# A vision tower on one core: W1 of the second experts held still in TensorE and 192 split as 128 and 64, with loads and clearing of the stages ahead moved

## Chip, cores and metric

The kernel runs on one core of a Trainium2 chip. The metric is the device time of one execution in microseconds; three runs of the kernel before gave 815.78, 816.93 and 819.45.

## What is computed

`reference(x, ...)` takes 128 images of 3 x 64 x 64 and returns 2048 tokens of width 192 (128 images of 16 tokens; 16 tiles of 128 tokens here). In short:

```
h = patches(x) @ (proj_weight @ pinv) + bias                      # tokens, 2048 x 192
h = h + attention0(layernorm(h))    # 12 heads of 16, relative positions
h = h + experts0(layernorm(h))      # 8 experts of 128, gated, top 2, and a shared one
h = h + attention1(layernorm(h))    # fake-quantised to 8 bits, scales per tensor
z = layernorm(h)
w, idx = softmax over the top 2 of (z @ Wr)                       # of 8 experts
h = h + sum over the two of w * (relu(z @ W1[e] + b1[e]) @ W2[e] + b2[e])   # 192 -> 768 -> 192
```

All of the last line is in 32-bit floats. Attention1's operands are small whole numbers in bf16.

## The kernel before

The program is a row of blocks, one for each stage; all engines end a block before the next one begins. In a block each engine has its own list of instructions, written out by `unrolled(n, stages)` (L103): in step s it issues, in the order of the list, `stage(s - lag)` for each pair (stage, lag). Semaphores tie the lists together, and an engine does its own instructions in order.

The first attention comes first, with its `project` of 128 moving columns at L505. Then, from 246 to 401 us, the first experts (L889 to L1084): `up` holds weights still and moves 512 tokens, 192 rows as 128 (L919) and then twice 64 on the two halves of the array's rows (L923), into two banks; `down` is L932.

**The second attention's projections** (block from L1108, 404 to 441 us). ScalarE first issues five loads of W2 (L1095 by L1179), then per tile `lift` (L1184), and VectorE `lower` (L1115), TensorE `turn` (L1155), ScalarE `copy_x` (L1191) follow. POOL only takes the maximum over the partitions at the end (L1146).

**Scores** (L1242, to 480 us). Eight pairs of tiles. ScalarE rounds keys and queries; the queries are spread by two activations (L1349). POOL stores the rounded values in memory (L1256), and SP loads the first two pairs' back as blocks on a diagonal (`load_v16`, L1237: six DMAs for a pair, L1239) into places that are zero elsewhere.

**Weighted values** (L1364, to 514 us). VectorE divides and rounds (`divide`, L1375, L1381), TensorE turns (L1416), ScalarE spreads (`keep_p`, two activations, L1444), TensorE multiplies (`attend`, L1429), ScalarE keeps (L1448), VectorE takes the maxima (L874, L1391, L1393). POOL clears the places of pairs 2 to 7 (L1402), and SP loads each after it is cleared. Then POOL adds the bias to h, tile by tile (L1404), and takes the maximum over the partitions (L1406).

**Output projection and routing** (L1476). ScalarE issues the last three loads of W2 and copies a matrix of ones' sums (`iota16`, L1778); SP issues W1 in eight loads (L1838) and b1. Per tile: `lift`, `lower`, `turn_o`, `keep_ot`, `project` (L1648), VectorE's `residual` (L1489) with mean and variance, a square root for four tiles at once (`deviation`, L1768), `norm` (L1501), and TensorE's `turn_x` (L1656) and `gate` (L1666) for the eight scores. VectorE ranks four tiles at a time (`order`). SP stores h (`sums_of`) and the normalised rows (`x_rows`, 192 values and 8 weights a row) as they come. When all scores are there, VectorE and TensorE work out a table: 39 tiles of 128 rows, each tile of one expert.

**Second experts** (same block, from L1603). POOL gathers a tile's rows (L1822, eight tiles ahead) and scatter-adds its result into `sums_of` (L1829), each after the one before has landed. Per tile TensorE does

- `turn_hot` (L1700): two transposes of the rows, copied by ScalarE's `copy_hot` (L1788) to `xsT`
- `up` (L1712): four matmuls with `xsT` held still and W1 moving, 384 columns each, 96 rows and then 97 (the last row adds the bias), into banks 0 and 1; ScalarE and VectorE each take the relu of a half (L1794, L1607)
- `turn_h` (L1724): six transposes of the hidden values; ScalarE and VectorE copy a half each (`keep`, L1799, L1613)
- `down` (L1735): six matmuls of 192 columns; VectorE adds b2 (`output`, L1619), ScalarE weighs (`weigh`, L1806).

TensorE's order is

```
unrolled(SLOT_TILES, [(down, 4), (turn_h, 3), (up, 2), (turn_hot, 1)])
```

A matmul of 32-bit floats shows as two records, a weight load with each; a transpose as one. At the end SP stores the sums (L1862).

## Time and profile before

| what | value |
|---|---|
| median of three runs | 816.93 us |
| the profiled execution's own time | 818.06 us |
| its span, first to last instruction | 816.4 us |
| TensorE busy | 651.1 us (80%), granted clock 0.83 on average |
| VectorE, ScalarE, POOL busy | 392.4, 255.5, 180.5 us |
| share of the chain that ended last: L1712, L1735, L1724 | 13%, 9%, 3% |
| relu and copy of 384 columns, ScalarE (L1794, L1799) | 491 ns each |

The profile is one execution of the program. Busy times are sums over the span; idle time of an engine that isn't the bound costs nothing. Where an engine waited, the row says in brackets how long, and what ended the wait. The granted clock is given as a share of 2.4 GHz: 0.50 is 1.2 GHz.

### The profile page before, as it was taken

To read this page: it belongs to the slowest core of one execution; us is meant where nothing else is said; L and a number is where in the kernel's file an instruction comes from. 1 tells how busy PE (TensorE), PEld (TensorE's weight loads), DVE (VectorE), ACT (ScalarE), POOL (GpSimd) and SP (SyncE) were. 2 spreads that over 40 slices of the span, in tenths; PEclk is the share of its full clock that TensorE was granted. 3 is DMA by queue.
4 is the path that set the end of the run, shared out by engine and by line. 5 is a ranking of instruction groups with operands and counts; after the bars stand their busy time and mean duration, and the time that the engine had idled before them with its cause. 6 is when DMAs were issued, how large, how long until landed. Compare 5 with 4: busy or idle time off the path is not lost. (4 is left out here: it accounts for less than half of the span.)

```text
span 816.4 us, 13712 instructions
## 1 busy us (share of the span) xinstructions
PE 651.1 (80%) x4550; PEld 483.9 (59%) x4550; DVE 392.4 (48%) x973; ACT 255.5 (31%) x578; POOL 180.5 (22%) x193
## 2 busy tenths in 40 slices
PE   6699997959988999999374223484599999999991
PEld 6689996947744555555232112263377777777770
DVE  0256662259655664746558983576422222222220
ACT  0133333227520111111187923431023333333330
POOL 3012211030030000000002555000325444544432
PEclk9799997559969999999755555555599999999997
DMA  9732222153001000000120214783112222222213
GB/s 284 138 102 85 86 58 30 68 99 50 2 0 30 0 1 2 0 1 0 59 87 9 34 15 24 199 237 91 36 20 36 36 41 41 35 36 41 40 20 92
DMA packets 84032, 46.24 MB, mean 57 GB/s; under 512 B 59389, under 2 KB 77582, under 8 KB 83942
## 3 DMA queue, kind: packets, MB, share of 16 engines
q1 hardware_dynamic: 69426, 28.24, 15.0%
q0 software_dynamic: 10048, 10.23, 7.7%
q10 hardware_dynamic: 4500, 7.00, 2.9%
q8 instruction: 35, 0.57, 0.3%
q14 instruction: 23, 0.19, 0.1%
HBM read 34.24 MB, written 12.75 MB: 58 GB/s over the span
## 5 line engine op out<-in xcount | busy, mean ns | idle before, releaser
L1712 PE MATMUL bank<-qks,big 96*128 (+1 forms) x312 | 110.1, 495 | 0.9 <-ACT big L1788 0.6
L1829 POOL DMA_INDIRECT sums_of<-xn,token_i x39 | 61.7, 1583 | 116.5 <-ACT xn L1806 113.8
L1735 PE MATMUL bank<-weights,big 128*128 x468 | 82.6, 326 | 0.8 <-ACT big L1799 0.8
L1016 DVE SCALAR_TENSOR_TENSOR h<-bank,comb,h 128x192 f32<-128x192 f32 x144 | 50.2, 410 | 59.1 <-PE bank L932 59.1
L1712 PEld LDWEIGHTS bank<-qks,big 96*128 96x128 f32 (+1 forms) x312 | 57.1, 193 | 34.0 <-issue 3.4
L1735 PEld LDWEIGHTS bank<-weights,big 128*128 128x128 f32 x468 | 75.1, 190 | 1.3 <-issue 1.0
L919 PE MATMUL bank<-xnT,weights 128*128 128x512 f32 x144 | 70.4, 612 | 0.5 <-PEq L621 0.5
L932 PEld LDWEIGHTS bank<-weights,qks 128*128 128x128 f32 x288 | 46.7, 192 | 30.5 <-issue 16.3
L1607 DVE TENSOR_SCALAR big<-bank 128x384 f32<-128x384 f32 x39 | 21.8, 558 | 87.8 <-PE bank L1712 87.8
L960 ACT ACTIVATE qks<-bank 128x512 f32<-128x512 f32 x36 | 21.5, 598 | 133.9 <-PE bank L923 130.2
L932 PE MATMUL bank<-weights,qks 128*128 128x192 f32 x288 | 57.5, 343 | 4.2 <-DVE qks L1007 3.5
L1822 POOL DMA_INDIRECT xnT<-x_rows,token_i x39 | 38.6, 989 | 75.5 <-DVE token_i L1601 64.0
L1619 DVE TENSOR_TENSOR big<-bank,xload 128x192 f32<-128x192 f32 x39 | 13.9, 358 | 68.2 <-PE bank L1735 68.2
L1799 ACT ACTIVATE big<-bank 128x384 f32<-128x384 f32 x39 | 19.1, 491 | 73.4 <-PE bank L1724 73.4
L474 POOL DMA_DIRECT2D v_scratch<-vt x32 | 19.4, 607 | 101.4 <-DVE vt L575 101.3
L923 PE MATMUL bank<-xnT,weights 64*128 64x512 f32 x144 | 41.2, 650 | 0.0
L919 PEld LDWEIGHTS bank<-xnT,weights 128*128 128x128 f32 x144 | 27.1, 197 | 20.6 <-issue 20.6
L494 PE MATMUL bank<-wtok,xload 128*128 128x192 f32 x192 | 36.3, 343 | 3.1 <-PEq L358 3.1
L494 PEld LDWEIGHTS bank<-wtok,xload 128*128 128x128 f32 x192 | 34.1, 203 | 3.3 <-issue 3.3
L1788 ACT ACTIVATE big<-bank 96x256 f32<-96x256 f32 x39 | 14.8, 380 | 58.4 <-PE bank L1700 58.4
L1724 PE MATMUL bank<-ident,big 128*128 128x128 f32 x234 | 32.2, 273 | 0.0
L1326 PE MATMUL bank<-weights,apart 96*32 96x96 bf16 x256 | 6.7, 278 | 29.9 <-DVE weights L1297 29.9
(284 smaller groups left out, 1141.7 us busy)
## 6 DMA issues: line engine op xcount, KB each, us to landing
xload<-in_x SPq DMA_DIRECT2D x16, 384.0 KB, 3.1
weights<-in_L_ffn_W ACTq DMA_DIRECT2D x8, 576.0 KB, 6.9
qks<-in_L_ffn_W SPq DMA_DIRECT2D x8, 576.0 KB
big<-in_L_tok_proj_weight SPq DMA_DIRECT2D x4, 576.0 KB, 8.1
v_scratch<-vt POOLq DMA_DIRECT2D x32, 48.0 KB, 2.1
pos_scratch<-big SPq DMA_DIRECT2D x8, 192.0 KB, 1.9
xload<-pos_scratch SPq DMA_DIRECT2D x8, 192.0 KB, 2.6
sums_of<-h SPq DMA_DIRECT2D x4, 384.0 KB, 8.0
```

The source lines that it names most:

```text
L494: mm = nc.tensor.matmul(bank[u][:, 0:E], xload[:, u, k * P:(k + 1) * P], wtok[:, k, :], start=(k == 0), stop=(k == KC - 1))
L919: nc.tensor.matmul(bank[2 * (e % 3) + w][:, :], w13a[:, w, e, :], xnT_p[:, w, cols], start=True, stop=False)
L923: mm = nc.tensor.matmul(bank[2 * (e % 3) + w][:, :], w13b[rows, e, :], xnT_p[rows, 1 - w, cols], start=False, stop=True)
L932: mm = nc.tensor.matmul(bank[6 + k // 2][:, (k % 2) * E:(k % 2 + 1) * E], hidden0[:, e % 3, k * P:(k + 1) * P], w2[:, e, :], start=True, s ...
L960: nc.scalar.activation(silu0[:, e % 3, :], bank[2 * (e % 3)][:, :], ACT.Silu)\
L1016: nc.vector.scalar_tensor_tensor(tile, bank[6 + k // 2][:, (k % 2) * E:(k % 2 + 1) * E], comb[:, ds(blk * TPB + k, 1), e:e + 1].rearrange( ...
L1607: nc.vector.tensor_scalar(hidden[:, u, FH:FF], bank[1][:, 0:FH], 0.0, None, ALU.max)\
L1712: mm = nc.tensor.matmul(bank[half][:, 0:FH], xsT[0:rows, u, c, :], w1_all[0:rows, ds(expert, 1), c, half * FH:(half + 1) * FH] .rearrange( ...
L1724: mm = nc.tensor.transpose(bank[2 + half][:, c * P:(c + 1) * P], hidden[:, t % 2, at:at + P], ident[:, :])
L1735: mm = nc.tensor.matmul(bank[6 + u][:, 0:E], hiddenT[:, u, c * P:(c + 1) * P], w2_all[:, ds(expert, 1), c, :].rearrange("p a n -> p (a n)" ...
L1822: pool.indirect_dma_start(out=xs[:, t % XS, :], out_offset=None, in_=x_rows, in_offset=bass.IndirectOffsetOnAxis(ap=token_i[:, t:t + 1], a ...
L1829: pool.indirect_dma_start(out=sums_of, out_offset=bass.IndirectOffsetOnAxis(ap=token_i[:, t:t + 1], axis=0), in_=xn[:, t % 2, :], in_offse ...
```

## The change

In the second experts W1 is now held still, so the hidden values come out turned and the six transposes go. 192 rows are taken as 128 and 64: W1 lies as `w1a` (the 128) and `w1b` (the 64, for columns 0 to 383 on partitions 0 to 63 and for 384 to 767 on 64 to 127), and the gathered row holds 256 values, the last 64 twice. In each step VectorE and ScalarE first copy the expert's W1 to `w1_now` (two buffers), from where TensorE loads it; b1 becomes the bias of the relus. The steps' order on every engine is changed. Of the stages ahead: places for seven pairs' values are cleared by POOL in the projections' block and loaded during the scores; POOL's additions of the bias to h go there too; W1 is loaded in the weighted values' block, W2 at the head of the last; b1 in the first experts; the two spreading activations become one; the square root is taken per tile, and the gates' lag falls from 11 to 7.

```diff
-        w1_all = qks[0:EH + 1, :].rearrange("p (e c f) -> p e c f", e=NE1, c=2)
+        w1a = qks[:, 0:NE1 * FF].rearrange("p (e f) -> p e f", e=NE1)
+        w1b = qks[:, NE1 * FF:NE1 * 3 * FF // 2].rearrange("p (e f) -> p e f", e=NE1)
+        w1_now = qks[:, NE1 * 3 * FF // 2:(NE1 + 2) * 3 * FF // 2].rearrange("p (u f) -> p u f", u=2)
+        b1c = sb("b1c", [P, NE1, FC])
         w2_all = weights[:, 0:NE1 * FC * E].rearrange("p (e c n) -> p e c n", e=NE1, c=FC)
-        hidden = big[:, 0:2 * FF].rearrange("p (u f) -> p u f", u=2)
         hiddenT = big[:, 2 * FF:4 * FF].rearrange("p (u f) -> p u f", u=2)
         y_sum = big[:, 4 * FF:4 * FF + 2 * E].rearrange("p (u e) -> p u e", u=2)
         y_out = big[:, 4 * FF + 2 * E + 4 * P:4 * FF + 4 * E + 4 * P].rearrange("p (u e) -> p u e", u=2)
         XS = 8
-        xs = xnT[:, 0:XS * (E + NE1)].rearrange("p (u e) -> p u e", u=XS)
-        xsT = big[0:EH + 1, 4 * FF + 2 * E:4 * FF + 2 * E + 4 * P].rearrange("p (u c t) -> p u c t", u=2, c=2)
+        xs = xnT[:, 0:XS * (2 * P + NE1)].rearrange("p (u e) -> p u e", u=XS)
+        xsT = big[:, 4 * FF + 2 * E:4 * FF + 2 * E + 4 * P].rearrange("p (u c t) -> p u c t", u=2, c=2)
...
-        x_rows = nc.dram_tensor("x_rows", [T + P, E + NE1], F32, kind="Internal").ap()
+        x_rows = nc.dram_tensor("x_rows", [T + P, 2 * P + NE1], F32, kind="Internal").ap()
...
+                for e in range(NE1):
+                    sp.dma_start(b1c[:, e, :], a["L1_ffn_b1"][0, e, :].rearrange("(c p) -> p c", p=P),
+                                 allow_slow_non_contiguous=True).then_inc(b1_loaded, 16)
 
...
+        SLOT16 = 2 * 2 * IPT * EH // 2
+        places16 = [vbd[:, n, :, :, :].rearrange("p g b k -> p (g b k)") for n in range(2)] + [
+            weights[0:EH, n * SLOT16:(n + 1) * SLOT16] for n in range((W13 + W2) // SLOT16)] + [
+            xnT[0:EH, 2 * T - SLOT16:2 * T]]
+        PLACES = len(places16)
+        v_slots16 = [place.bitcast(BF16).rearrange("p (b k) -> p b k", k=EH) for place in places16]
...
+                for place16 in places16[2:]:
+                    nc.gpsimd.memset(place16, 0.0)
+                for t in range(NT):
+                    nc.gpsimd.tensor_tensor(h[:, t, :], h[:, t, :], bproj[:, :], ALU.add)
...
-                load_w2(act, range(EARLY_W2))
...
-                for n in range(2):
-                    sp.wait_ge(v_stored16[n], 64)
+                for n in range(PLACES):
+                    sp.wait_ge(v_stored16[n % 2], 64 * (n // 2 + 1))
                     load_v16(sp, n)
...
+                nc.tensor.matmul(bank[7][:, 0:P], ones16[:, :], upper16[:, :], start=True, stop=True).then_inc(counted, 1)
...
-                    for w, dest in enumerate(spread16(n)):
-                        nc.scalar.activation(dest, images[:, :, w, :], ACT.Identity, bias=rounding[0:EH, 1:2])\
-                            .then_inc(q5, 1)
+                    nc.scalar.activation(spread16(n), images, ACT.Identity, bias=rounding[0:EH, 1:2]).then_inc(q5, 1)
 
...
+                for n in range(PLACES, PAIRS):
+                    sp.wait_ge(o_ps6, n - PLACES + 1)
                     load_v16(sp, n)
+                w1_in = a["L1_ffn_W1"].rearrange("e r f -> r e f")
+                rest = w1_in[EH - REST1:EH, :, FF:2 * FF]
+                for dest, src in ((w1a[0:EH, :, :], w1_in[:, :, 0:FF]), (w1a[EH:P, :, :], w1_in[0:P - EH, :, FF:2 * FF]),
+                                  (w1b[0:REST1, :, :], rest[:, :, 0:FH]), (w1b[REST1:P, :, :], rest[:, :, FH:FF])):
+                    sp.dma_start(dest, src).then_inc(w1_loaded, 16)
 
...
-                for n in range(2, PAIRS):
-                    nc.gpsimd.memset(places16[n], 0.0).then_inc(v_zero, 1)
-                for t in range(NT):
-                    nc.gpsimd.tensor_tensor(h[:, t, :], h[:, t, :], bproj[:, :], ALU.add).then_inc(h_biased, 1)
...
-                    for w, dest in enumerate(spread16(n)):
-                        nc.scalar.activation(dest, images[:, :, w, :], ACT.Copy).then_inc(pt6, 1)
+                    nc.scalar.activation(spread16(n), images, ACT.Copy).then_inc(pt6, 1)
 
...
-                    if t % GROUP == 0:
-                        dve.wait_ge(sdev7, t // GROUP + 1)
-                        nc.vector.reciprocal(sdevs[:, 1, t:t + GROUP], sdevs[:, 0, t:t + GROUP]).then_inc(inv7, 1)
-                        dve.wait_ge(inv7, t // GROUP + 1)
+                    dve.wait_ge(sdev7, t + 1)
+                    nc.vector.reciprocal(sdevs[:, 1, t:t + 1], sdevs[:, 0, t:t + 1]).then_inc(inv7, 1)
+                    dve.wait_ge(inv7, t + 1)
...
-                unrolled(NT, [(keep_gate, 12), (order, 12), (norm, 9), (residual, 3), (lower, 0)])
+                unrolled(NT, [(keep_gate, 8), (order, 8), (norm, 5), (residual, 3), (lower, 0)])
...
+                def stage_w(t):
+                    expert = expert_of(dve, t)
+                    wait(dve, up9, 2 * t - 2)
+                    nc.vector.tensor_copy(w1_now[:, t % 2, 0:FF], w1a[:, ds(expert, 1), :].rearrange("p a f -> p (a f)"))\
+                        .then_inc(wd9, 1)
+
                 def relu(t):
                     u = t % 2
+                    expert = expert_of(dve, t)
                     dve.wait_ge(up9, 2 * t + 2)
-                    wait(dve, turn9, 2 * t - 2)
-                    nc.vector.tensor_scalar(hidden[:, u, FH:FF], bank[1][:, 0:FH], 0.0, None, ALU.max)\
-                        .then_inc(rd9, 1)
-
-                def keep(t):
-                    dve.wait_ge(turn9, 2 * t + 2)
                     wait(dve, y9, t - 1)
-                    nc.vector.tensor_copy(hiddenT[:, t % 2, FH:FF], bank[3][:, 0:FH]).then_inc(td9, 1)
+                    for c in range(FC // 2):
+                        nc.vector.tensor_scalar(
+                            hiddenT[:, u, FH + c * P:FH + (c + 1) * P], bank[2 * u + 1][:, c * P:(c + 1) * P],
+                            b1c[:, ds(expert, 1), FC // 2 + c:FC // 2 + c + 1].rearrange("p a c -> p (a c)"), 0.0,
+                            ALU.add, ALU.max).then_inc(rd9, 1)
 
...
-                unrolled(SLOT_TILES, [(output, 4), (keep, 3), (relu, 2)])
+                unrolled(SLOT_TILES, [(stage_w, 1), (relu, 2), (output, 3)])
 
...
-                unrolled(NT, [(gate, 11), (turn_x, 10), (project, 3), (turn_o, 1)])
+                unrolled(NT, [(gate, 7), (turn_x, 6), (project, 3), (turn_o, 1)])
...
-                    for c in range(2):
-                        mm = nc.tensor.transpose(bank[4 + u][0:EH, c * P:(c + 1) * P],
-                                                 xs[:, t % XS, c * EH:(c + 1) * EH], ident[:, :])
+                    nc.tensor.transpose(bank[4 + u][:, 0:P], xs[:, t % XS, 0:P], ident[:, :])
+                    mm = nc.tensor.transpose(bank[4 + u][:, P:2 * P],
+                                             xs[:, t % XS, P:2 * P], ident[:, :])
                     mm.then_inc(tr9, 1)
 
                 def up(t):
                     u = t % 2
-                    expert = expert_of(pe, t)
                     pe.wait_ge(xt9, t + 1)
-                    for half in range(2):
-                        wait(pe, (ra9, rd9)[half], t)
-                        for c in range(2):
-                            rows = EH + c
-                            mm = nc.tensor.matmul(
-                                bank[half][:, 0:FH], xsT[0:rows, u, c, :],
-                                w1_all[0:rows, ds(expert, 1), c, half * FH:(half + 1) * FH]
-                                .rearrange("p a f -> p (a f)"), start=(c == 0), stop=(c == 1))
-                        mm.then_inc(up9, 1)
-
-                def turn_h(t):
-                    for half in range(2):
-                        pe.wait_ge((ra9, rd9)[half], t + 1)
-                        wait(pe, (ta9, td9)[half], t)
-                        for c in range(FC // 2):
-                            at = half * FH + c * P
-                            mm = nc.tensor.transpose(bank[2 + half][:, c * P:(c + 1) * P],
-                                                     hidden[:, t % 2, at:at + P], ident[:, :])
-                        mm.then_inc(turn9, 1)
+                    pe.wait_ge(wa9, t + 1)
+                    pe.wait_ge(wd9, t + 1)
+                    wait(pe, ra9, FC // 2 * (t - 1))
+                    wait(pe, rd9, FC // 2 * (t - 1))
+                    for c in range(FC // 2):
+                        cols = slice(c * P, (c + 1) * P)
+                        for r in range(2):
+                            nc.tensor.matmul(bank[2 * u + r][:, cols], w1_now[:, u, r * FH + c * P:r * FH + (c + 1) * P],
+                                             xsT[:, u, 0, :], start=True, stop=False)
+                        for r in range(2):
+                            rows = slice(REST1 * r, REST1 * (r + 1))
+                            mm = nc.tensor.matmul(bank[2 * u + r][:, cols], w1_now[rows, u, FF + c * P:FF + (c + 1) * P],
+                                                  xsT[rows, u, 1, :], start=False, stop=True)
+                            if c == FC // 2 - 1:
+                                mm.then_inc(up9, 1)
 
                 def down(t):
                     u = t % 2
                     expert = expert_of(pe, t)
-                    pe.wait_ge(ta9, t + 1)
-                    pe.wait_ge(td9, t + 1)
                     wait(pe, yb9, t - 1)
-                    for c in range(FC):
+                    for c in (0, 3, 1, 4, 2, 5):
+                        pe.wait_ge((ra9, rd9)[c // 3], 3 * t + c % 3 + 1)
                         mm = nc.tensor.matmul(bank[6 + u][:, 0:E], hiddenT[:, u, c * P:(c + 1) * P],
                                               w2_all[:, ds(expert, 1), c, :].rearrange("p a n -> p (a n)"),
                                               start=(c == 0), stop=(c == FC - 1))
                     mm.then_inc(y9, 1)
 
-                unrolled(SLOT_TILES, [(down, 4), (turn_h, 3), (up, 2), (turn_hot, 1)])
+                unrolled(SLOT_TILES, [(up, 2), (turn_hot, 1), (down, 3)])
 
...
-                load_w2(act, range(EARLY_W2, NE1))
...
-                    if t % GROUP != GROUP - 1:
-                        return
                     act.wait_ge(ln7, 2 * t + 2)
-                    tiles = slice(t + 1 - GROUP, t + 1)
-                    nc.scalar.activation(sdevs[:, 0, tiles], meanvars[:, tiles, 1], ACT.Sqrt, bias=eps[:, 0:1])\
+                    nc.scalar.activation(sdevs[:, 0, t:t + 1], meanvars[:, t, 1:2], ACT.Sqrt, bias=eps[:, 0:1])\
...
-                unrolled(NT, [(copy_x, 10), (deviation, 4), (keep_ot, 1), (lift, 0)])
+                unrolled(NT, [(copy_x, 6), (deviation, 4), (keep_ot, 1), (lift, 0)])
...
+                def stage_w(t):
+                    expert = expert_of(act, t)
+                    wait(act, up9, 2 * t - 2)
+                    nc.scalar.activation(w1_now[:, t % 2, FF:FF + FH], w1b[:, ds(expert, 1), :].rearrange("p a f -> p (a f)"),
+                                         ACT.Copy).then_inc(wa9, 1)
+
                 def relu(t):
+                    u = t % 2
+                    expert = expert_of(act, t)
                     act.wait_ge(up9, 2 * t + 1)
-                    wait(act, turn9, 2 * t - 2)
-                    nc.scalar.activation(hidden[:, t % 2, 0:FH], bank[0][:, 0:FH], ACT.Relu).then_inc(ra9, 1)
-
-                def keep(t):
-                    act.wait_ge(turn9, 2 * t + 1)
                     wait(act, y9, t - 1)
-                    nc.scalar.activation(hiddenT[:, t % 2, 0:FH], bank[2][:, 0:FH], ACT.Copy).then_inc(ta9, 1)
+                    for c in range(FC // 2):
+                        nc.scalar.activation(hiddenT[:, u, c * P:(c + 1) * P], bank[2 * u][:, c * P:(c + 1) * P], ACT.Relu,
+                                             bias=b1c[:, ds(expert, 1), c:c + 1].rearrange("p a c -> p (a c)"))\
+                            .then_inc(ra9, 1)
 
...
-                unrolled(SLOT_TILES, [(keep, 3), (weigh, 5), (relu, 2), (copy_hot, 1)])
+                unrolled(SLOT_TILES, [(stage_w, 1), (relu, 2), (copy_hot, 1), (weigh, 3)])
...
-                for e in range(NE1):
-                    sp.dma_start(w1_all[0:EH, e, :, :].rearrange("p c f -> p (c f)"), a["L1_ffn_W1"][e, :, :])\
-                        .then_inc(w1_loaded, 16)
-                sp.dma_start(w1_all[EH:EH + 1, :, 1, :], a["L1_ffn_b1"]).then_inc(w1_loaded, 16)
-
+                load_w2(sp, range(NE1))
...
+                    sp.dma_start(x_rows[rows, E:2 * P].rearrange(tile_rows, p=P), rows_x[:, tiles, P:E])\
+                        .then_inc(x_stored, 16)
```

## Rows read from the trace of the kernel before

**Rows 1.** The chain of waits in the second experts: start us, us, what
```profile
601.57 2.59 PE bank L1712 x8
...
777.69 1.95 PE bank L1735 x12
779.64 0.66 PE bank L1724 x6
...
791.12 2.59 PE bank L1712 x8
```

**Rows 2.** Busy by engine (PE, PEld, DVE, ACT, POOL; instructions), PEclk, DMA share, GB/s
```profile
590.00:790.00 200.00, 199.67 (x1031) 156.63 (x1030) 54.06 (x110) 66.03 (x146) 87.21 (x67) 1.00 0.24 35
```

**Rows 3.** Timeline of the end: start us, us, engine line operation out<-in count [idle before, releaser]
```profile
801.73 1.55 POOL L1829 DMA_INDIRECT sums_of<-xn,token_i  x1 [2.68 <-ACT xn L1806]
805.99 1.55 POOL L1829 DMA_INDIRECT sums_of<-xn,token_i  x1 [2.70 <-DMA sums_of<-xn,token_i]
809.53 0.62 SPq L1862 DMA_DIRECT2D out<-sums_of  x1
```

**Rows 4.** Timeline in the first experts, TensorE: 128 rows, 64 rows, 128 rows
```profile
302.06 1.88 PE L919 MATMUL bank<-xnT,weights 128*128 128x512 f32 x4
302.49 0.19 PEld L919 LDWEIGHTS bank<-xnT,weights 128*128 128x128 f32 x1 [0.24 <-issue]
303.87 1.13 PE L923 MATMUL bank<-xnT,weights 64*128 64x512 f32 x4
...
304.93 1.57 PE L932 MATMUL bank<-weights,qks 128*128 128x192 f32 x8
```

**Rows 5.** Timeline in the first attention: loads of the weights for 128 moving columns
```profile
103.61 0.93 PEld L505 LDWEIGHTS bank<-xt,wk 96*96 96x96 f32 x8
```

**Rows 6.** Groups of instructions by form: count, busy us, mean ns, idle before
```profile
L549 ACT ACTIVATE apart<-bank 96x128 f32<-96x128 f32 x32 | 6.9, 268 | 0.0
...
L1040 DVE TENSOR_SCALAR big<-big,qi 96x1152 f32<-96x1152 f32 x1 | 0.8, 816 | 0.0
```

**Rows 7.** Timeline of attention's weighted values: POOL, DVE, PE
```profile
482.62 9.02 POOL L1402 MEMSET qks<- 96x1536 f32 x6 [2.94 <-POOLq L1242]
483.25 0.96 DVE L1381 TENSOR_SCALAR v<-xload 128x384 bf16<-128x384 f32 x1
485.75 0.83 PE L1429 MATMUL bank<-vbd,apart 96*32 96x96 bf16 x32 [0.83 <-ACT apart L1444]
...
488.01 0.83 PE L1429 MATMUL bank<-vbd,apart 96*32 96x96 bf16 x32 [0.83 <-ACT apart L1444]
...
491.75 0.36 DVE L1381 TENSOR_SCALAR scores<-xload 128x384 bf16<-128x384 f32 x1 [0.20 <-PE bank L1416]
498.52 8.80 POOL L1404 TENSOR_TENSOR h<-h,bproj 128x192 f32<-128x192 f32 x16 [6.89 <-issue]
...
506.47 0.83 PE L1429 MATMUL bank<-qks,apart 96*32 96x96 bf16 x32 [1.87 <-DMA qks<-v_scratch]
...
508.66 0.21 DVE L1393 TENSOR_SCALAR peak<-small,prod 128x1 f32<-128x1 f32 x1
513.14 0.38 POOL L1406 PARTITION_ALL_REDUCE peaks<-peak  x1 [5.82 <-issue]
```

**Rows 8.** Timeline of the second attention's projections, its head
```profile
403.64 2.68 ACTq L1095 DMA_DIRECT2D weights<-in_L_ffn_W  x5
...
408.77 0.26 DVE L1115 TENSOR_SCALAR scores<-xn 128x192 bf16<-128x192 f32 x1 [1.39 <-ACT xn L1184]
```

**Rows 9.** Timeline of the output projection and the gates
```profile
514.55 1.34 ACTq L1095 DMA_DIRECT2D weights<-in_L_ffn_W  x3
...
524.25 0.41 DVE L1489 SCALAR_TENSOR_TENSOR h<-bank,prod,h 128x192 f32<-128x192 f32 x1
...
528.67 1.02 PE L1666 MATMUL bank<-gate,xt 96*128 96x8 f32 x4
```

**Rows 10.** Busy by engine, clock and DMA in the output projection
```profile
529.50:545.50 16.00, 14.53 (x73) 11.96 (x73) 12.62 (x47) 6.29 (x15) 0.00 (x0) 0.50 1.03 260
```

68 lines of the change are left out of this document (29 added, 39 removed).

## The prediction, made before the result was known

> **What bounds the kernel now.** I read the chain of waits first, as it says which engine sets the end. From the first gather of the second experts to the end it is almost only TensorE: the step's matmuls of L1712 start at 601.57 us for tile 3 and at 791.12 us for tile 38, so a step takes 189.55 / 35 = 5.42 us, and it holds 2.59 (up, L1712), 1.95 (down, L1735), 0.66 (six transposes, L1724) and the rest, 0.22, for the two transposes of the rows [rows 1]. The busy times of 590 to 790 us confirm it: TensorE 199.67 of 200 us at a granted clock of 1.00 (2.4 GHz), VectorE 54, ScalarE 66, POOL 87 [rows 2]. Last I looked at what becomes the bound when TensorE gets shorter. At the tail the scatter-adds run one behind the other: 801.73, then 805.99, so 4.26 us each, and the store goes out at 809.53 [rows 3]. A step can't fall below 4.26 us.
>
> **The second experts, up.** The change removes the six transposes (0.66 us) and replaces four matmuls of 384 columns by twelve of 128: six with 128 rows and six with 64, these in pairs on the two halves of the array's rows. The trace has the same construction in the first experts: four records of 128 rows and 512 columns, then two pairs of 64 rows [rows 4]. A record there takes 0.43 us (302.06 to 302.49), so the four end at 303.78; the pair starts at 303.87, and the four half records need only 1.13 us, so they do run two by two. But from 302.06 to the next full matmul at 304.93 pass 2.87 us, where six slots of 0.43 make 2.57, and the load of 0.11 us at 304.93 is exposed too: 1.57 us for its eight records of 0.16 and a tail of 0.16. Each change between full and half thus costs (2.87 + 0.11 - 2.57) / 2 = 0.20 us. The new step makes six of them: the order is three times two full, then two half.
> At 128 columns a record takes at most 0.93 / 8 = 0.12 us, and 0.11 without the last one's tail [rows 5]. So one of three blocks costs 4 x 0.11 + 0.20 + 2 x 0.11 + 0.20 = 1.06 us, three 3.18; the last change meets transposes, whose load is shorter, and I take 3.13. With 0.22 and 1.95 the step is 5.30 us against 5.42. Bounds: with the changes free it is 4.10, so 4.26; with the halves one after another it is 5.30 + 0.66 = 5.96. I stay by the row, the nearest there is.
> Beside it lie, per step, on ScalarE a copy of 384 columns (about 0.5), three relus with a bias of 128 columns (0.27 each by the copy from a bank, and about 0.1 for the operand), the copy of the rows and the weighing, some 2.5 us; on VectorE a copy of 768 columns, 0.6 by 0.82 for 1152 [rows 6], three relus of about 0.3 and the bias, 1.9 us. Each gets two more register loads a step. Nothing queued behind them is late: copies come first in the step, two steps ahead of their use; the copy of the rows stands behind the relus and is ready some 1.6 us after up ends, while TensorE has 0.22 + 1.95 = 2.17 us of work. This cover of 0.55 us is the thinnest. Rows gathered are 1056 bytes instead of 800, eight tiles ahead, hidden.
> From up(0) to up(38): 36 x 0.12 = -4.2, the start +0.2: **-4.0**. Tail: from the end of the last up (793.7) to the last scatter-add (805.99) it is 12.3 us now. In the new order down(36) stands ahead of up(38), and two downs follow it: down(37) ends 1.95 after up, its scatter-add starts at +3.4, the last one 4.26 later, at +7.7: **-4.6**.
>
> **Attention's weighted values.** Now POOL clears six places (9.02 us), SP loads them behind that, and TensorE waits for them: its attends start at 485.75, 488.01 (2.26 apart, no load awaited) and at last, the eighth, 506.47 [rows 7]. With seven places loaded beside the scores, and the eighth as soon as the first is free (six loads, some 5 us, 14 us ahead of its use), seven steps of about 2.2 remain, of which the merged copy takes 0.06 each; and VectorE's 0.96 us operation falls to the 0.36 that it takes once the clearing is over. The last attend is at 485.1 + 7 x 2.15 = 500.2: **-6.3**. Then VectorE's maximum is ready at 508.9, but POOL's reduction starts at 513.14, after its 16 additions (8.80 us) and 5.82 us of nothing. Both are gone here: **-4.1**.
> Their new place is the projection stage, 404 to 441 us, where POOL idles: 9 us x 5/6 of clearing, 6.9, 8.8 and 5.8 make 29 us of 37, so its reduction isn't late. But the clearing runs beside VectorE. There each tile takes 0.26 + 1.39 = 1.65 us, a closed loop through a VectorE operation of 0.26 [rows 8] of the kind that went from 0.36 to 0.96. No row has the two together: bounds 0 and +0.6 for some 10 tiles, +6. I take **+3.0**, five tiles fully and five in part. The Trainium skill, SBUF — State Buffer, "SBUF: two separate sides", has the two engines shut each other out of one pair of ports for a whole instruction; by that rule the sum would be near the upper bound, 3 us more.
> The five loads of W2 leave ScalarE's queue at the head of that stage, 2.68 us with nothing else to do: **-2.7**. The one copy of the queries instead of two saves ScalarE 0.2 per pair, but VectorE paces all but the first pairs: **-0.6** (0 to -1).
>
> **The output projection and routing.** Three W2 loads and the ones' matmul and copy leave ScalarE's head, 1.34 + 0.2 [rows 9]: **-1.5**. Gates move from lag 11 to 7. Gate 0 starts at 528.67 now; step 7 is where VectorE adds tile 4, 524.25, so it starts near 524.5: **-4.2**, for afterwards gates go at the pace of the loop through transposing, copying and gating, whatever the lag. Per tile a square root (ScalarE has room) and a reciprocal, 12 more of 0.17 with a wait on VectorE, partly seen: **+1.0** (0 to +3).
>
> **DMA.** SP gets 8 bias loads in the first experts (155 us long, queue idle), W1 as four loads in the weighted values, W2 as eight at the head of the last stage, and five stores more, of 256-byte rows. The same 9.4 MB, W1 earlier. The engines of DMA are full from 529.5 to 545.5 (share 1.03, 260 GB/s) [rows 10]. Begun near 490, 14 MB and 2300 short rows need 55 to 65 us: done by 545 to 555, while the first gather would come near 562. I take 0; bounds 0 and +8.
>
> **The sum**: -4.0 - 4.6 - 6.3 - 4.1 + 3.0 - 2.7 - 0.6 - 1.5 - 4.2 + 1.0 = -24.0 us. It is made against the profiled execution (818.06 us, span 816.4), which lies 1.1 above the median of 816.93: **793 us**.
>
> **Rivals.**
> A. The changes between full and half are hidden at 128 columns, by loads ahead. Then the scatter-adds bind at 4.26 us: 37 x 1.04 = 38 less, **755 us**. For it: no row shows such changes at 128 columns. Against: in all the pairs of the first experts the 0.20 is paid. The Trainium skill, TensorE: Matmul & The Clock Gate, "Measured speedup vs the span model", charges about 4 ns for each tile beyond the first and nothing for a change of mode, which is this rival; the trace doesn't agree. The Trainium skill's page TensorEngine Tiling (Array Packing), Key Properties, says the contrary, that changing the tiling mode drains TensorE; this the trace bears out with 0.20 us. Chance 0.09.
> B. Slower: the two halves don't overlap at 128 columns, as their loads are as long as their matmuls. A block then has four half records instead of two slots, and one exposed load of 0.11 at each side: 0.44 more, 1.3 a tile, 49 in all: **842 us**. It decides from 24 / 37 / 3 = 0.22 us a block on. Against it: the half records of 512 columns need 1.13 us and not 1.71. Chance 0.08.
> C. DMA is late: SP can't issue the W1 loads at once, holds the end of the stage, or the stores of the rows come behind W2 and the first gather waits: +8, **801 us**. Chance 0.13.
> My own case has 0.70. Its spread (the +3, the +1, 0.1 us in each step either way) is 785 to 803. The range of 776 to 808 holds it and C, and leaves out A, B and the thin ends of the others. A measurement of this kernel can tell 0.5%, 4 us, from no change. Faster by more: A, my case, C: 0.90; B is slower, part of it by less than I think: slower 0.07, same 0.03.
>
> **What would show it.** Up starts 5.3 us apart; three blocks of 1.06 us with two gaps of 0.2 in each; no transposes of the hidden values. Gaps missing and a POOL that waits for its own landings: A. Half records in sequence: B. TensorE idle ahead of up on the copy of the rows: my cover of 0.55 was wrong. The eighth attend 14 to 15 us after the first, POOL's reduction right behind VectorE's maximum, the first tiles of the projections longer than 1.65 us by what VectorE's 0.26 grew. Gate 0 near 10 us after the stage's start. If the step is over 5.9 us, the prediction is wrong.

## The result and the profile after

The changed kernel takes 804.24 us (median of four runs, 802.55 to 806.02) against 816.80 for the kernel before beside it: a ratio of 0.984 (95% interval 0.981 to 0.987), 12.6 us less, where 24 were forecast. Its profiled execution spans 803.9 us against 816.4. Stage times below are from one profiled execution of each kernel, medians from all executions; where the two differ, both are given.

The steady step came as forecast. The chain of waits of the changed kernel, two steps of it (start us, us, what):

```profile
605.08 1.95 PE bank L1738 x12
607.03 0.44 PE bank L1723 x4
607.47 0.42 PE bank L1727 x4
607.89 0.64 PE bank L1723 x4
608.53 0.42 PE bank L1727 x4
608.96 0.64 PE bank L1723 x4
609.60 0.42 PE bank L1727 x4
610.39 1.95 PE bank L1738 x12
```

Down (L1738) starts every 5.31 us (605.08 to 610.39), against 5.42 in [rows 1]. The six transposes are gone, and up is three blocks of 1.06 us (607.47 to 608.53 to 609.60), each of 128-row products (L1723) and 64-row products (L1727). Busy by engine, in the columns of [rows 2]:

```profile
591.00:785.00 194.00, 194.00 (x1391) 167.35 (x1389) 64.78 (x181) 77.35 (x217) 89.77 (x69) 1.00 0.27 42
```

TensorE is still the bound. The end, which answers to [rows 3], as a timeline:

```profile
788.91 1.55 POOL L1831 DMA_INDIRECT sums_of<-xn,token_i  x1 [3.58 <-ACT xn L1808]
...
793.10 1.55 POOL L1831 DMA_INDIRECT sums_of<-xn,token_i  x1 [2.64 <-DMA sums_of<-xn,token_i]
796.69 0.59 SPq L1863 DMA_DIRECT2D out<-sums_of  x1
```

The last two scatter-adds are 4.19 us apart; the store goes out 11.3 us after the end of the last up (785.4), where it was 15.8.

Where the 12.5 us of the two spans lie is best seen by stage. Each stage runs from one named instruction to another, read from the timelines of both:

| stage | before | after | change | forecast |
|---|---|---|---|---|
| all ahead, to the reciprocal at the projections' head | 401.28 | 401.84 | +0.56 | 0 |
| projections, to POOL's reduction | 39.69 | 39.85 | +0.2 | +0.3 |
| scores, first to last product | 27.92 | 27.37 | -0.55 | -0.6 |
| from there to the first step of the output projection | 40.7 | 34.9 | -5.9 | -10.4 |
| from there to the choice of experts | 49.2 | 45.9 | -3.3 | -4.7 |
| routing, to the first gather | 15.43 | 15.41 | 0 | 0 |
| second experts, first gather to last scatter-add | 228.37 | 224.53 | -3.8 | -8.6 |

The small steps between them make up the rest. The loss against the forecast is thus in three places: 4.5 us in the weighted values, 1.4 in the gates, 4.8 in the second experts. As to the last, the first 22.1 us before the change (first turned rows, 582.12, to the third down, 604.22) became 26.4 (573.20 to 599.60): nearly all of it is at the start.

**The weighted values.** TensorE's timeline in the changed kernel:

```profile
496.40 0.83 PE L1441 MATMUL bank<-weights,apart 96*32 96x96 bf16 x32 [0.73 <-issue]
...
498.56 0.75 PE L1441 MATMUL bank<-xnT,apart 96*32 96x96 bf16 x28 [0.73 <-issue]
503.37 0.27 PE L1441 MATMUL bank<-xnT,apart 96*32 96x96 bf16 x4 [4.06 <-issue]
...
504.96 0.83 PE L1441 MATMUL bank<-vbd,apart 96*32 96x96 bf16 x32 [0.73 <-issue]
```

Six attends go out 2.15 us apart, as forecast. In the seventh, 28 of 32 products are done and then TensorE stands for 4.06 us and waits for nothing that the profile names ("issue"). The last attend comes at 504.96, not 500.2. What the DMA engines did meanwhile, as a window in the columns of [rows 2]:

```profile
498.50:503.50 5.00, 0.88 (x32) 0.68 (x32) 0.55 (x1) 0.34 (x1) 0.00 (x0) 0.50 1.04 214
```

And the queues in the same window (kind: packets, MB, share of 16 engines):

```profile
q1 hardware_dynamic: 358, 1.05, 102.1%
q8 instruction: 1, 0.02, 1.7%
```

They are full, share 1.04, with the W1 loads that SP issued at 490.53, and in these 5 us one packet of instructions came in, between 500 and 501. The profile doesn't name the engine that it was for.

POOL's reduction answers to [rows 7]: 27.30 us idle, then right behind VectorE's maximum, as forecast:

```profile
507.46 0.35 POOL L1418 PARTITION_ALL_REDUCE peaks<-peak  x1 [27.30 <-DVE peak L1409]
```

**The start of the second experts.** TensorE's timeline before the change:

```profile
582.12 0.64 PE L1700 MATMUL bank<-ident,xnT 128*96 128x128 f32 x2 [4.90 <-DMA xnT<-x_rows,token_i]
583.37 5.48 PE L1712 MATMUL bank<-qks,big 96*128 x8 [0.61 <-ACT big L1788]
```

And after it:

```profile
573.20 0.45 PE L1708 MATMUL bank<-ident,xnT 128*128 128x128 f32 x1 [5.03 <-DMA xnT<-x_rows,token_i]
...
574.34 1.22 PE L1723 MATMUL bank<-big,qks 128*128 128x128 f32 x4 [0.47 <-ACT big L1784]
575.49 0.80 PE L1727 MATMUL bank<-big,qks 64*128 64x128 f32 x4
...
581.39 1.22 PE L1723 MATMUL bank<-big,qks 128*128 128x128 f32 x4 [0.73 <-ACT big L1784]
...
590.92 0.61 PE L1723 MATMUL bank<-big,qks 128*128 128x128 f32 x4
```

Four 128-row records take 1.22 us at 574.34 and 581.39, and 0.61 at 590.92: the first are at 1.2 GHz, the last at 2.4. In windows of half a microsecond (columns of [rows 2]) the granted clock leaves 0.50 at 589.0 to 589.5 before the change, some 6 us after the first up product:

```profile
588.50:589.00 0.50, 0.50 (x3) 0.35 (x2) 0.01 (x1) 0.00 (x0) 0.00 (x0) 0.50 0.63 192
589.00:589.50 0.50, 0.50 (x5) 0.45 (x3) 0.50 (x1) 0.19 (x1) 0.00 (x0) 0.68 0.05 13
```

After the change it leaves 0.50 at 590.0 to 590.5, 16 us after that product:

```profile
590.00:590.50 0.50, 0.50 (x3) 0.50 (x3) 0.00 (x0) 0.00 (x0) 0.00 (x0) 0.55 0.00 0
```

up(1) also waited 0.73 us for ScalarE's copy of the rows.

### The profile page after: what moved, and what is told of

Same layout as the page of the kernel before. It is cut to its first block and busy times, and to the rows that moved or that the text cites. A ratio compares the mean times of both kernels' runs of the same rounds, so it can differ in the third digit from the quotient of the medians.

```text
span 803.9 us, 15056 instructions
## 1 busy us (share of the span) xinstructions
PE 650.4 (81%) x4940; PEld 501.0 (62%) x4940; DVE 406.4 (51%) x1063; ACT 268.4 (33%) x652; POOL 177.8 (22%) x190
## 3 DMA queue, kind: packets, MB, share of 16 engines
q10 hardware_dynamic: 3348, 2.28, 1.2%
## 5 line engine op out<-in xcount | busy, mean ns | idle before, releaser
L1738 PE MATMUL bank<-weights,big 128*128 x468 | 83.9, 330 | 0.0
L1723 PE MATMUL bank<-big,qks 128*128 128x128 f32 x468 | 82.5, 300 | 1.2 <-ACT big L1784 1.2
L1738 PEld LDWEIGHTS bank<-weights,big 128*128 128x128 f32 x468 | 76.7, 193 | 0.1
L1622 DVE TENSOR_SCALAR big<-bank,b1c 128x128 f32<-128x128 f32 x117 | 34.0, 345 | 78.6 <-PE bank L1727 78.4
L1723 PEld LDWEIGHTS bank<-big,qks 128*128 128x128 f32 x468 | 65.4, 197 | 11.8 <-ACT big L1784 2.0
L1727 PE MATMUL bank<-big,qks 64*128 64x128 f32 x468 | 59.4, 332 | 0.0
L1799 ACT ACTIVATE big<-bank,b1c 128x128 f32<-128x128 f32 x117 | 34.5, 365 | 58.5 <-PE bank L1727 58.4
L1727 PEld LDWEIGHTS bank<-big,qks 64*128 64x128 f32 x468 | 36.4, 191 | 14.7 <-issue 1.3
L1808 ACT ACTIVATE xn<-big,xnT 128x192 f32<-128x192 f32 x39 | 17.7, 455 | 67.1 <-DVE big L1631 63.8
```

What stands on the lines that cost most here:

```text
L1622: nc.vector.tensor_scalar(hiddenT[:, u, FH + c * P:FH + (c + 1) * P], bank[2 * u + 1][:, c * P:(c + 1) * P], b1c[:, ds(expert, 1), FC // 2 ...
L1723: nc.tensor.matmul(bank[2 * u + r][:, cols], w1_now[:, u, r * FH + c * P:r * FH + (c + 1) * P], xsT[:, u, 0, :], start=True, stop=False)
L1727: mm = nc.tensor.matmul(bank[2 * u + r][:, cols], w1_now[rows, u, FF + c * P:FF + (c + 1) * P], xsT[rows, u, 1, :], start=False, stop=True)
L1738: mm = nc.tensor.matmul(bank[6 + u][:, 0:E], hiddenT[:, u, c * P:(c + 1) * P], w2_all[:, ds(expert, 1), c, :].rearrange("p a n -> p (a n)" ...
L1799: nc.scalar.activation(hiddenT[:, u, c * P:(c + 1) * P], bank[2 * u][:, c * P:(c + 1) * P], ACT.Relu, bias=b1c[:, ds(expert, 1), c:c + 1]. ...
```

## The experiments

Two theories stood at first. **Theory:** the change does what the forecast says, and two things that it left out give back half: a packet of TensorE's own instructions late behind the W1 loads, and a longer start at 1.2 GHz. **Rival:** the missing time lies in the parts themselves (the lags, the shared ports of VectorE and POOL, the changes of rows).

### Two single causes, and the parts

**e1: W1 later.**

```diff
                 w1_in = a["L1_ffn_W1"].rearrange("e r f -> r e f")
+                sp.wait_ge(o_ps6, PAIRS)
```

> The changed kernel with one wait more: its four W1 loads, issued at 490.53 us beside the weighted values' pairs 4 to 7, wait until the last pair's products are done (about 500 us). Theory (instruction packet): in the changed kernel's trace TensorE stops for 4.06 us inside pair 6's products (28 of 32 recorded by 499.3, the last 4 at 503.37), released by nothing that the profile names, while the DMA engines are full (share 1.0 or more, 210 GB/s) with the W1 loads and one packet of 16 KB of the queue of instructions falls into 500 to 501. If the stop is a late instruction packet behind those loads, the hole goes, the last attend starts near 500.8 instead of 504.96, and the stage after starts some 4 us earlier. The loads then land near 520 to 530, still ahead of 569, but they lie beside the W2 loads and the output projection, where a packet of instructions may be late instead. Total 800 us (ratio to before 0.979 to 0.981) if nothing is late there; 804 if a hole of the same size appears in the output projection. Rival (the stop belongs to the instruction stream, or to a missing wait of the profile, whatever the DMA engines do): the hole stays at pair 6 with 4 us, total 804.

Measured: 801.27 us, ratio 0.980 (0.979 to 0.981), 3.0 us better than the changed kernel. The stop is gone, the attends run 15.12 us from first to last (7 x 2.16), and from the scores to the choice it takes 76.94 us instead of 80.72. Two rows of e1's timeline, the last two attends:

```profile
494.14 0.83 PE L1442 MATMUL bank<-xnT,apart 96*32 96x96 bf16 x32 [0.73 <-issue]
...
496.29 0.83 PE L1442 MATMUL bank<-vbd,apart 96*32 96x96 bf16 x32 [0.73 <-issue]
```

So the stop hangs on the W1 loads. Whether it is a packet of instructions, e9 tests.

**e2: the 64-row products together.**

```diff
                     for c in range(FC // 2):
                         ...
                         for r in range(2):
                             nc.tensor.matmul(... xsT[:, u, 0, :], start=True, stop=False)
+                    for c in range(FC // 2):
+                        cols = slice(c * P, (c + 1) * P)
                         for r in range(2):
                             ...
                             mm = nc.tensor.matmul(... xsT[rows, u, 1, :], start=False, stop=True)
```

> The changed kernel with the order of the up products alone changed: in each tile all six 128-row products first, then all six 64-row ones, instead of three blocks of two and two. The same 24 records' work, 2 changes between 128 and 64 rows a tile instead of 6. Theory (each change of rows costs 0.2 us, as the blocks of 1.06 us show: 4 steps of 0.11, 0.20, 2 steps of 0.11, 0.20): up takes 12 steps of 0.11, 6 steps of 0.11 and two changes, 6 x 0.11 x 2 + 3 x 2 x 0.11 + 2 x 0.20 = 2.4 us against 3.13; the step falls from 5.31 to 4.5 to 4.6 us and 39 steps give 28 to 31 us: total 774 to 777 us, if the scatter-adds' chain (about 4.3 us a step) does not become the bound; if it does, still under 780. Rival (the block's 1.06 us is the products' own time, a 64-row record taking 0.2 us more by itself wherever it stands): the step stays at 5.3 us, total 804. Second rival (half the gain, since only entering the 64-row mode costs, or copies and relus become the bound): step 4.9, total 790.

Measured: 771.33 us, ratio 0.943 (0.942 to 0.945). This kernel leaves out the 128-row part of the first two of each bank's three column blocks, though it issues every product: the flag `start` on a later block of a bank makes the 64-row products of the blocks before it overwrite instead of add. e5 is the same with that part kept; its edit against e2:

```diff
-                                             xsT[:, u, 0, :], start=True, stop=False)
+                                             xsT[:, u, 0, :], start=(c == 0), stop=False, ...)
```

> The up products regrouped as in e2 (six of 128 rows, then six of 64), with the flag that begins a sum set on the first product of each bank alone, so that every 64-row product adds to the 128-row one that stands ahead of it; e2, with the flag on all three column blocks of a bank, kept only the 64-row part of two of the three. The flag changes no time: step 4.52 us as in e2, total 771 us (ratio 0.943). A rival, that adding into a bank costs more than overwriting it, would give more than 771.3, by up to 0.1 us a step, 775.

Measured: 770.64 us, ratio 0.943 (0.940 to 0.946). The chain of waits of e5, one step:

```profile
654.35 1.95 PE bank L1740 x12
656.30 1.34 PE bank L1723 x12
657.64 0.87 PE bank L1729 x12
658.51 0.26 PE bank L1708
658.77 0.11 PE bank L1709
658.88 1.14 PE bank L1740 x7
```

The step is 4.53 us (654.35 to 658.88), 0.78 less than 5.31, with four changes of rows fewer: 0.195 us each, the 0.20 of [rows 4]. Over 39 steps that is 30.4 us. By the traces the second experts take 35.9 us less (188.6 for 224.5), the other 5.5 being nearly all at the start (below); by the medians the total fell by 33.6. Both rivals of e2 fall: a 64-row record costs no more than another by itself, and nothing else binds at 4.53. The Trainium skill's TensorEngine Tiling (Array Packing), Key Properties, has each change of tiling mode drain TensorE; these traces agree, with 0.195 us. The Trainium skill, TensorE: Matmul & The Clock Gate, "Measured speedup vs the span model", reckons a pack of tiles as one matmul's time and about 4 ns for each tile beyond the first; by that formula alone e5 would have changed nothing, and the trace doesn't agree.

**e3: the lags and roots as before.** Gates 11 behind instead of 7, square roots and reciprocals for four tiles at once.

```diff
-                unrolled(NT, [(gate, 7), (turn_x, 6), (project, 3), (turn_o, 1)])
+                unrolled(NT, [(gate, 11), (turn_x, 10), (project, 3), (turn_o, 1)])
...
+                    if t % GROUP == 0:
+                        nc.vector.reciprocal(sdevs[:, 1, t:t + GROUP], sdevs[:, 0, t:t + GROUP]).then_inc(inv7, 1)
```

> The changed kernel with one part undone: the gates' and layer norms' places in the order of stage 7 (gate 11, turn 10, norm 9, copy 10, keep 12 tiles behind) and the square roots and reciprocals by groups of four, as before. By the prediction's terms the earlier gates gave 4.2 us and the per-tile square roots cost 1.0: the undone part should cost 3.2 us, total 807.5. By the two traces the stage from its start to the last choice went from 49.2 to 45.9 us, of which 1.5 is the earlier start of the output projection, so that the lags are worth 1.8 us: total 806. If the shorter lags gave nothing, because what bounds this stage is VectorE's work (16.6 us busy in 20), the total stays at 804.

Measured: 806.80 us, ratio 0.987 (0.986 to 0.989), 2.6 worse; from the stage's first step to the choice 47.64 us against 45.83. The part is worth 1.8 us by the stage times, not 3.2; the medians, with 2.6, can't tell the two apart.

**e4: TensorE at work ahead of the second experts.**

```diff
                 pe.wait_ge(w2_loaded, 16 * NE1)
+                for n in range(8):
+                    nc.tensor.matmul(bank[0][:, 0:E], ident[:, :], w2_all[:, 0, n % FC, :], start=True, stop=True)
```

> The changed kernel with eight products more on TensorE, 128x128 by 128x192 in fp32, with no use, between the last product of the routing (568.2 us) and the first transpose of the second experts (573.2), written into a bank that up(0) overwrites: TensorE works in these 5 us instead of idling. In the trace of the changed kernel the granted clock is 0.50 from 500 to 590.3 us, so the second experts' first 16 us run at 1.2 GHz; before the change the clock rose 5.9 us after the first up product, after it 15.9 us after. Theory (the level rises once TensorE has been busy for a stretch without the idle time that stands before up(0) and between up(0) and up(1)): the rise comes near 575 to 580 instead of 590.3, and the work of 574 to 590 takes 5 to 7 us less; total 798 to 799. Rival (the level's rise does not hang on the idle time ahead of it): the rise stays near 590, total 804; the eight products may also overrun the first gather's landing, by at most 1 us.

Measured: 798.46 us, ratio 0.976 (0.975 to 0.978), 5.8 better. Windows of e4 (columns of [rows 2]): the added products begin at 564.88, and up(0) at 570.98 runs at full clock.

```profile
565.00:567.50 2.50, 2.50 (x10) 2.50 (x9) 1.53 (x7) 0.47 (x1) 0.50 (x1) 0.50 0.00 0
567.50:575.00 7.50, 5.60 (x37) 4.14 (x36) 1.67 (x5) 1.57 (x6) 5.67 (x7) 0.99 0.33 91
```

### Is the slow start the change's own?

**e7: the same eight products in the kernel before**, and **e12: the kernel before again**, for a second trace.

> The kernel before with the same eight products ahead of its second experts (which there follow the last product of the routing near 577 and end before the first transpose at 582.1). Theory: the changed kernel's start of the second experts missed its forecast by about 4 us because its products of 128 columns, with their changes of rows and the wait between up(0) and up(1), left the clock low for 15.9 us after the first of them, against 5.9 before. Then the same products are worth less before the change: the 5.9 us at 1.2 GHz can give back 3.0 us at most: total 814 (ratio 0.996). Rival (the cold stretch costs the two kernels the same, and the missing 4 us lie elsewhere): the gain is e4's, 5.8 us, total 812.

> The kernel before once more, unchanged, for a second trace of it. Five traces with the changed kernel's own order of up (the changed kernel, e1, e3, e8, e9) had the clock rise 14 to 17 us after the first up product, two with the regrouped order (e2, e5) 8.8 and 2.5 us after it; of the kernel before there is one trace, 5.8 us. Theory (the late rise belongs to the changed kernel's order of up, and the start of the second experts cost the change some 4 us): the rise comes within 3 to 9 us again, and the 22.1 us from the first turned rows to the third down are 20.5 to 23.5. Rival (the time of the rise is chance in every kernel): 14 us or more, and 26 us. Total 817 to 818, ratio 1.00.

Measured: e7 812.99 us, ratio 0.994 (0.992 to 0.996); e12 818.31, ratio 1.000 (0.998 to 1.002). TensorE's timeline in e7, where the first up takes 2.85 us and not 5.48:

```profile
582.89 2.85 PE L1714 MATMUL bank<-qks,big 96*128 x8 [0.69 <-ACT big L1790]
```

The stretch from the first turned rows to the third down, by trace:

| | no products added | with them |
|---|---|---|
| before | 22.10, e12 22.11 | e7 19.34 |
| after | 26.40; e1, e3, e8, e9: 26.71, 25.43, 26.87, 26.76 | e4 19.59 |
| after, regrouped | e2 20.10, e5 17.88 | e6 16.44 |

With TensorE at work ahead, before and after differ by 0.25 us, near the forecast's +0.2; without, by 3.3 to 4.8. In e12 the clock rose 5.5 us after the first up product; in the five traces with blocks of two and two, 14.1 to 17.1 us after; regrouped, 8.8 and 2.5. So e12's rival falls: the late rise is not chance, but it does come at other distances in one and the same list of instructions. One thing does not fit: e7's medians gain 5.1 us (3.3 to 6.7), its second experts in the trace 2.9. e7's median lies halfway between the 814 of its theory and the 812 of its rival, and decides nothing. By the medians of e4 and e7 (798.46 and 812.99) the change is worth 14.5 us with TensorE at work ahead and 12.6 without, so the slow start costs it 1.9 us there, where the traces say 4. That it costs the change something both show; how much, in an execution of the middle, stays open. The time ahead of the second attention, which no edit of an experiment touches, lies between 397.5 and 402.0 us in these profiled executions, so one execution's total can't be held against medians to a microsecond; times of single stages can be compared from trace to trace.

### The stop, moved

**e9: sixteen products ahead of the weighted values.**

```diff
+                for n in range(16):
+                    nc.tensor.matmul(bank[4][:, 0:P], ident16[:, :], upper16[:, :], start=True, stop=True)
+
                 def turn(n):
```

> The changed kernel with 16 products of no use on TensorE (128x128 by 128x128, bf16, into a bank that this stage does not use) ahead of the weighted values' first transposes, where TensorE waits some 10 us anyway. In the changed kernel and in e2, e3, e4 and e5 TensorE stopped for 3.5 to 4.1 us at the same place, ahead of product 248 counted from that first transpose (the last 4 of pair 6's 32), and not at all in e1. Theory (a late packet of TensorE's own instructions behind the W1 loads): the packets' borders lie at fixed places of TensorE's stream, so 16 products more in front move the stop 16 products earlier in the work: ahead of product 232, after 12 of pair 6's 32. Its size stays near 4 us, total 804. Rival (the stop belongs to pair 6's data, say its loads or its slot): it stays ahead of product 248. If the packet, now asked for some 0.5 us sooner, is ahead of the loads, the stop shrinks; total 800 to 804.

Measured: 803.81 us, ratio 0.983 (0.980 to 0.986). TensorE's timeline in e9:

```profile
498.56 0.43 PE L1444 MATMUL bank<-xnT,apart 96*32 96x96 bf16 x12 [0.73 <-issue]
500.49 0.59 PE L1444 MATMUL bank<-xnT,apart 96*32 96x96 bf16 x20 [1.49 <-issue]
```

The stop moved from behind product 28 to behind product 12, by the sixteen added, and nothing of pair 6's data had changed. It belongs to a place in TensorE's list of instructions, and it is there only while the W1 loads run (e1). So what comes late is most likely a packet of TensorE's instructions. The packets in the traces agree, by windows of 1 us: in the changed kernel, e2, e3, e4, e5, e8 and e9 one falls into the window that begins 3.0 to 3.5 us before TensorE goes on (500 to 501 for 503.37; in e9 497 to 498 for 500.49), and in e1 its like comes at 490 to 491, ahead of the products at 494.14. Whose instructions a packet holds no row says, so this last link is argued. The stop also shrank to 1.49 us, not the 4 of e9's theory but as its last sentence allowed. In e2, e3, e4, e5 and e8 it stands where it stood, 3.5 to 3.8 us long.

### POOL beside VectorE

**e8: clearing twice.**

```diff
                 for place16 in places16[2:]:
-                    nc.gpsimd.memset(place16, 0.0)
+                    nc.gpsimd.memset(place16, 0.0).then_inc(cleared, 1)
+                pool.wait_ge(cleared, PLACES - 2)
+                for place16 in places16[2:]:
+                    nc.gpsimd.memset(place16, 0.0)
```

> The changed kernel with POOL's five clearings of the weights' columns done twice, one after the other, at the head of the projection stage. In the changed kernel VectorE's copy of q and v took 0.72, 1.36 and 1.36 us on the first three tiles, which lie beside these 6.9 us of clearing, against 0.26 on the others, and each of these tiles 2.74 us instead of 1.65. Theory (contention): 6.9 us more of clearing slow three tiles more, by 1.1 us each, so 3 us in all: total 807.5. Rival (the first tiles are slow for another reason, such as the block's start): total 804.

Measured: 805.53 us, ratio 0.985 (0.983 to 0.988), where 807.5 was expected; the total alone tells little (+1.3), the stage tells it: 42.13 us from head to reduction against 39.85. Timeline of the changed kernel there:

```profile
404.18 5.55 POOL L1157 MEMSET weights<- 96x1536 f32 x4 [1.05 <-POOLq L891]
404.95 0.72 DVE L1126 TENSOR_SCALAR scores<-xn 128x192 bf16<-128x192 f32 x1 [1.06 <-ACT xn L1198]
...
407.06 1.36 DVE L1126 TENSOR_SCALAR scores<-xn 128x192 bf16<-128x192 f32 x1 [1.39 <-ACT xn L1198]
...
409.68 1.37 POOL L1157 MEMSET xnT<- 96x1536 f32 x1
409.80 1.36 DVE L1126 TENSOR_SCALAR scores<-xn 128x192 bf16<-128x192 f32 x1 [1.39 <-ACT xn L1198]
...
412.55 0.26 DVE L1126 TENSOR_SCALAR scores<-xn 128x192 bf16<-128x192 f32 x1 [1.39 <-ACT xn L1198]
```

VectorE's 0.26 us operation takes 1.36, as long as one clearing of 1.37, and is back at 0.26 once they end. In e8 two tiles more are slowed, not the three expected: 2 x 1.1 = 2.2, the 2.28 of the stage.

```profile
411.58 1.36 DVE L1127 TENSOR_SCALAR scores<-xn 128x192 bf16<-128x192 f32 x1 [1.39 <-ACT xn L1202]
...
414.33 1.37 DVE L1127 TENSOR_SCALAR scores<-xn 128x192 bf16<-128x192 f32 x1 [1.38 <-ACT xn L1202]
...
417.08 0.26 DVE L1127 TENSOR_SCALAR scores<-xn 128x192 bf16<-128x192 f32 x1 [1.39 <-ACT xn L1202]
```

Beside POOL's additions of the bias (from 417.70 in the changed kernel, 8.9 us for 16) the same operation takes 0.26 to 0.37 us, so the additions hardly slow it.

### A better version

**e6: e5, e1 and e4 together; e10: e6 and two small edits; e11: e10 and one more.** e10 puts ScalarE's copy of the rows ahead of its relus, and takes roots and reciprocals by two tiles; e11 puts VectorE's ranking last in its step.

```diff
-                unrolled(SLOT_TILES, [(stage_w, 1), (relu, 2), (copy_hot, 1), (weigh, 3)])
+                unrolled(SLOT_TILES, [(stage_w, 1), (copy_hot, 1), (relu, 2), (weigh, 3)])
...
-                unrolled(NT, [(keep_gate, 8), (order, 8), (norm, 5), (residual, 3), (lower, 0)])
+                unrolled(NT, [(keep_gate, 8), (norm, 5), (residual, 3), (lower, 0), (order, 8)])
```

> e5, e1 and e4 together: up products regrouped, W1 loads issued after the last pair's products, eight products ahead of the second experts. If the three are independent, 771.3 less 3.0 (e1's gain) less e4's gain. e4 gained 5.8 us where the clock rose at 590.3; in e2's trace it rose at 580.3, 9 us after the first up product, and the 9 us of cold work (about 8 busy) can give back 4 at most: total 764 to 765 us (ratio 0.935). If the scatter-adds' chain binds once TensorE is ahead, 766 to 768. If the W1 loads, now landing near 520, make the eight products or the routing late, 768 or more.

> e6 with two edits more. ScalarE's copy of the turned rows goes ahead of its relus in each step of the second experts: in e6 up(1) waited 0.98 us for that copy, which came after up(0)'s relus; it should start with its transposes' end, 0.5 us after them, so 0.5 to 0.9 us less at the start and nothing in the steady step, where TensorE never waits. And the gates' square roots and reciprocals by two tiles instead of one: 8 reciprocals of 0.15 us fewer on VectorE, which is busy nearly all the time there, 0.5 to 1.2 us less between the first and the last gate (34.3 us). Total 762.1 less 1 to 2: 760 to 761. Rival for the copy (the relus, now 0.4 us later, make down(t) wait): the step grows, up to 0.4 x 39 = 15 us.

> e10 with VectorE's five operations that rank four tiles' gates (2.1 us in one piece, every fourth tile) at the end of their iteration instead of ahead of the normalization, for which TensorE idled 1.06 us each time in the changed kernel (released by the norm at L1509). Theory: the three idle times of 1.06 us go, and VectorE's total stays, so that the first to the last gate takes 1 to 3 us less: 758 to 760 us. Rival (VectorE's total work sets the pace there, and the idle times of TensorE cost nothing): no change from e10.

| | us | ratio (95%) | scores' end to choice | experts |
|---|---|---|---|---|
| e6 | 762.09 | 0.933 (0.930 to 0.936) | 77.05 | 187.16 |
| e10 | 761.60 | 0.932 (0.930 to 0.934) | 76.78 | 186.87 |
| e11 | 763.34 | 0.935 (0.933 to 0.937) | 78.25 | 186.66 |

e6 is 8.5 us below e5 by the medians, where 6 to 7 were expected; the stages of the two traces show 4.6 of it (3.1 up to the choice, 1.5 in the second experts), and where the rest lies is not shown. e10's edits give 0.3 us each by the stages and can't be told from e6 by the medians; its expectation of 1 to 2 us was too high. e11 is a miss, 1.5 us more up to the choice where 1 to 3 less were expected: the wait of some 1.1 us ahead of the turning gave way to a longer one for the gates to be kept. It stands three times in e11 and in none of the others; the first:

```profile
524.45 0.99 PE L1680 MATMUL bank<-gate,xt 96*128 96x8 f32 x4 [2.19 <-DVE logits L1516]
```

Here the five operations in one piece hold VectorE, and with it TensorE, at either place in its list.

## Why the forecast was too good

The measured 804.24 us lies inside the forecast's range of 776 to 808 but above the 785 to 803 of its own case. That it falls near rival C's 801 is luck: the loads and the first gather that C asked after were not late (15.41 us from the choice to the gather, 15.43 before).

- **The step of the second experts** was right: 5.31 against 5.30, with blocks of 1.06 and changes of 0.20. The row of the first experts carried over to 128 columns. Rivals A and B fall; e5 prices A's claim directly. **The tail** was right: -4.5 against -4.6.
- **The start of the second experts**, put at +0.2, is the first step that failed. It was +4.3, most of what made -3.8 of the -8.6 forecast for loop and tail. Of it 4.05 is gone by the traces when TensorE is at work ahead in both kernels (e4, e7), so it is the lower clock; by the medians only 1.9 is. That a shorter list of work at the start needn't end sooner at 1.2 GHz, I had not asked. Why the clock rises later behind blocks of two and two is not settled: e2 and e5 show only that another order of the same products brings it sooner. The thin cover of 0.55 us, the copy behind the relus, was named rightly and failed only in up(1), at 0.73 us.
- **The last attend at 500.2** is the second. The seven steps of 2.15 were right, and e1 shows them whole; the stop of 4.06 us was in no term. The DMA term took 0, its bounds asked after loads, stores and the first gather (rival C's 8 us), and those were in fact never late; what came late were, as far as e1 and e9 show, TensorE's own instructions. It costs 3.8 us by e1's stages, 3.0 by its medians.
- **POOL's reduction** (-4.1) came as forecast, right behind the maximum.
- **Contention** (+3.0): +2.7 in the three tiles slowed (0.46 + 1.10 + 1.10), and 0.1 beside the additions. The sum held for another reason than given: fewer tiles, each slowed by more than the +0.6 that was the upper bound for one. That the sum held is luck in part. The rule of the Trainium skill (SBUF — State Buffer, "SBUF: two separate sides"), each engine shut out for a whole instruction, is what the trace shows beside the clearings, 1.36 beside 1.37. Beside the additions of 0.56 us each, the operation's 0.26 to 0.37 doesn't show it.
- **W2's loads off ScalarE** (-2.7): the first tile began 3.41 us after the last operation on the scales (406.56 and 403.15), now 0.70 (404.39 and 403.69). **Queries**: -0.55 for -0.6. **The output projection's head**: 1.58 to 0.04 us, the -1.5 forecast.
- **The gates** (-4.2 + 1.0): gate 0 came at 9.2 us of the stage; it was 14.1. The prediction's sign for it, "near 10", leaves out the head's 1.5; by its terms it should have come at 8.4, so 0.8 are lost ahead of it. There TensorE waits 2.10 us for VectorE's `v`, behind a load of ScalarE's tables for the square root, 1.28 us, which comes ahead of the third `lift` here; no run tests this. From the first to the last gate it takes 34.3 us, not 32.7, so 1.6 for the 1.0 of the roots; e3 puts the whole part at 1.8 to 2.6 instead of 3.2.

Together: -24.0, and against it +4.8 in the second experts, +4.5 in the weighted values, +1.4 in the gates and +0.6 ahead of it all, give -12.7; the spans say -12.5.

## What to carry to other kernels

A matmul that takes 128 and 64 rows in turn pays for each change between them, so issue all of one kind first: here 0.195 us each and 30 us in all, more than twice what the whole change gave. A load that is early and hidden can still hold up an engine in the middle of its list, here TensorE for 4.06 us, most likely because its instructions come through the same DMA engines. When a large load is moved, look in the new trace for such stops with "issue" as their only reason, and try the load a few microseconds later, as e1 does. And when a stage's first part is cut short, read at which clock it runs and when that rises before counting the cut as gained.

## What the runs showed of the hardware

- TensorE stopped 3.5 to 4.1 us in mid-list, with "issue" as the only reason, while the DMA engines were full; the place moved by 16 products when 16 were put in front (1.49 us there), and the stop was gone with the load held back.
- The clock rose 14.1 to 17.1 us after the first up product behind blocks of two and two, 5.9 and 5.5 before the change, 8.8 and 2.5 regrouped (e2, e5), though TensorE was busy in nearly all of this time in each. Behind the eight products of 192 columns it rose 2.7 to 5.9 us after the first of them.
- A sum's first-product flag reaches beyond its own columns: in e2, where it was set again on the second and third column block of a bank before the 64-row products came, these overwrote the first two blocks instead of adding; set once a bank (e5), they added, in the same time. The relative error of e2's result, 0.0315, is what the reference gives with just these 128-row parts left out.
- VectorE's operation of 0.26 us took 1.36 beside POOL's clearing (1.37 each), and 0.26 to 0.37 beside its additions (0.56 each).
